# Local attention in steps of four heads: wider scores and softmax, whole 128x128 transposes, new step lists

## What was changed

An attention step of scores, maximum, subtraction, exponential, sum and reciprocal takes four heads (768 columns) instead of two, so a unit has two such steps instead of four. The score tensor in PSUM is twice as wide in the same two banks; two probability buffers of four heads replace four of two heads. Normalisation on GpSimd and the transposes still go by two heads. The eight transposes of a step, each of 64 rows into one of two banks, become four of 128 rows, all into one bank, which alternates from step to step. All step lists are written anew; of these only the middle one is shown.

```diff
-        L_P = [c(2 * NTS * P).rearrange("p (v t n) -> p v t n", v=2, t=NTS) for _ in range(4)]
-        L_PK = [c(2 * 2 * NTS * QS).rearrange("p (r v t n) -> p r v t n", r=2, v=2, t=NTS) for _ in range(4)]
-        L_NM, L_SM, L_RS = [[c(2 * NTS) for _ in range(4)] for _ in range(3)]
+        L_P = [c(4 * NTS * P).rearrange("p (v m n) -> p v m n", v=2, m=2 * NTS) for _ in range(2)]
+        L_PK = [c(2 * NTS * P).rearrange("p (v t n) -> p v t n", v=2, t=NTS) for _ in range(4)]
+        L_NM, L_SM, L_RS = [[c(4 * NTS) for _ in range(2)] for _ in range(3)]
...
         ORDER = {
-            "pe": "0T0 1S0 2P0 0T1 2P1 0T2 2P2 0C0 2P3 0T3 1S1 0C1 2P4 2P5 1S2 2P6 2P7 1S3 2P8 2P9 1T0 2S0 1T1 3P0 3P1 "
-                  "1T2 1C0 1T3 3P2 1C1 3P3 2F0 2S1 2F1 3P4 2F2 3P5 2F3 2S2 3P6 2F4 3P7 2F5 2F6 3P8 2S3 3P9 2F7",
-            "act": "0F6 0X2 1P8 1P9 0X3 0T0 2P0 0T1 2P1 0T2 1X0 2P2 2P3 0D0 0T3 2R 2P4 2P5 1X1 2P6 2P7 1X2 2P8 2P9 1T0 "
-                  "1X3 0D1 1T1 3P0 1T2 3P1 1T3 1D0 3P2 1D1 3P3 3R 2X0 2F1 3P4 3P5 2X1 2F3 2F4 3P6 3P7 2F5",
-            "dve": "1E1 1S3 1E2 2S0 1E3 3P0 3P1 3P2 3P3 2F0 4N 2F2 2S1 2F3 2E0 2S2 2F4 2E1 2F5 2F6 2S3 2E2 2F7 2E3 3S0 "
-                  "4P0 4P1 4P2 4P3 3S1 3E0 3S2",
-            "pool": "0X1 0X2 2P0 0X3 2P1 2P2 2P3 2K0 2K1 2K2 2K3 1X0 1X1 1X2 1X3 3P0 3P1 3P2 3P3 2F2 3K0 3K1 3K2 3K3 2X0",
+            "pe": "0T0 2P0 2P1 1S0 0T1 2P2 2P3 0T2 0T3 2P4 0C0 2P5 0C1 1S1 2P6 2P7 2P8 2P9 1T0 3P0 1T1 3P1 1T2 1T3 3P2 "
+                  "1C0 1C1 3P3 2F0 2S0 2F1 3P4 2F2 3P5 2F3 2S1 3P6 2F4 2F5 3P7 2F6 3P8 3P9 2F7",
+            "act": "0F6 1P8 0X1 1P9 2P0 2P1 2P2 0T0 0T1 2P3 0T2 0T3 2R 1X0 2P4 2P5 0D0 2P6 2P7 1X1 2P8 2P9 1T0 0D1 3P0 "
+                   "1T1 1T2 1T3 3P1 3P2 1D0 1D1 3P3 3R 2F1 2X0 3P4 3P5 2F3 2F4 3P6 2F5 3P7",
+            "dve": "1E0 1S1 1E1 3P0 3P1 3P2 3P3 2F0 2S0 2F2 2F3 2E0 4N 2F4 2F5 2S1 2F6 2F7 2E1 4P0 4P1 4P2 4P3 3S0",
+            "pool": "0X1 0X2 0X3 2P0 2P1 2P2 2P3 2K0 2K1 2K2 2K3 1X0 1X1 1X2 1X3 3P0 3P1 3P2 3P3 2F2 3K0 3K1 3K2 3K3 "
+                    "2X0",
         }
...
-        SCORES = PS[:, S_BANK:S_BANK + 2, 0:NTS * QSPAN].rearrange("p v (t z) -> p v t z", t=NTS)
-
-        def seen(n):
-            return L_P[n][:, :, :, WIN:P]
+        SCORES = PS[:, S_BANK:S_BANK + 2, 0:2 * NTS * QSPAN].rearrange("p v (m z) -> p v m z", m=2 * NTS)
+
+        def seen(j):
+            return L_P[j][:, :, :, WIN:P]
+
+        def seen_pair(n):
+            return L_P[n // 2][:, :, n % 2 * NTS:(n % 2 + 1) * NTS, WIN:P]
 
         def by_query(x):
-            return x.rearrange("p (v t o) -> p v t o", v=2, o=1).to_broadcast([P, 2, NTS, QSPAN])
+            return x.rearrange("p (v m o) -> p v m o", v=2, o=1).to_broadcast([P, 2, 2 * NTS, QSPAN])
+
+        def by_query_pair(x, n):
+            return x.rearrange("p (v m o) -> p v m o", v=2, o=1)[:, :, n % 2 * NTS:(n % 2 + 1) * NTS, :].to_broadcast([P, 2, NTS, QSPAN])
 
         def proj_bank(j):
             return PROJ + j % 2
...
                 k = 4 * u + n
                 if what == "S":
 
-                    if k:
-                        pe.wait_ge(p_max, 2 * k)
+                    if u or n:
+                        pe.wait_ge(p_max, 2 * (2 * u + n))
                     for v, r in ((0, 0), (1, 1), (0, 1), (1, 0)):
-                        pe.matmul(PS[sub(r, QS), S_BANK + v, 0:NTS * QSPAN], IDB[half(v), half(v)], Q_BANDS[half(v), b or r, :],
-                                  start=True, stop=False, skip_group_check=True)
+                        bands = Q_BANDS[half(v), b or r, :, :].to_broadcast([QS, 2, NTS * QSPAN])
+                        pe.matmul(PS[sub(r, QS), S_BANK + v, 0:2 * NTS * QSPAN].rearrange("p (m z) -> p m z", m=2), IDB[half(v), half(v)],
+                                  bands, start=True, stop=False, skip_group_check=True)
                     if n == 0:
                         pe.wait_ge(p_tev, NJ * (u + 1))
-                    for t in range(NTS):
+                    for m in range(2 * NTS):
                         for v, r in ((0, 0), (1, 1), (0, 1), (1, 0)):
-                            k0 = b * TS + t * P + r * QS
-                            mm = pe.matmul(PS[sub(r, QS), S_BANK + v, sub(t, QSPAN)], L_QT[half(v), 4 * g + n, k0:k0 + QS],
-                                           L_KT[half(v), 4 * g + n, k0:k0 + QSPAN], start=False, stop=t == NTS - 1, skip_group_check=True)
+                            h, k0 = 4 * g + 2 * n + m // NTS, b * TS + m % NTS * P + r * QS
+                            mm = pe.matmul(PS[sub(r, QS), S_BANK + v, sub(m, QSPAN)], L_QT[half(v), h, k0:k0 + QS],
+                                           L_KT[half(v), h, k0:k0 + QSPAN], start=False, stop=m == 2 * NTS - 1, skip_group_check=True)
                     mm.then_inc(p_s, 1)
                 elif what == "T":
 
                     pe.wait_ge(p_nrm, k + 1)
-                    if k:
-                        pe.wait_ge(p_pte, k)
+                    if k > 1:
+                        pe.wait_ge(p_pte, k - 1)
                     for c in range(2 * NTS):
-                        for r in range(2):
-                            mm = pe.transpose(PS[:, PT_BANK + r, sub(c, QS)], L_P[n][half(r), c // NTS, c % NTS, :], IDF[half(r), half(r)])
+                        mm = pe.transpose(PS[:, PT_BANK + k % 2, sub(c, P)], L_P[n // 2][:, c // NTS, n % 2 * NTS + c % NTS, :], IDF[:, :])
                     mm.then_inc(p_pt, 1)
                 elif what == "C":
 
...
                                 for v in range(2):
                                     values = (V_EARLY, V_OWN)[r][:, NTS * b + t, 8 * g + 4 * n + 2 * j + v, :]
                                     mm = pe.matmul(PS[half(v), PV_BANK + n, j * TS + t * P + r * QS:j * TS + t * P + (r + 1) * QS], values,
-                                                   L_PK[2 * n + j][:, r, v, t, :], start=True, stop=True, skip_group_check=True)
+                                                   L_PK[2 * n + j][:, v, t, sub(r, QS)], start=True, stop=True, skip_group_check=True)
                     mm.then_inc(p_pv, 1)
 
             through_units("pe", attend, lambda u, what, n: l1f_project(pe, u, what, n), lambda i, n: l1f_ff_tensor(pe, i, n),
...
             def attend(u, what, n):
                 k = 4 * u + n
                 if what == "X":
-                    act.wait_ge(p_max, 2 * k + 2)
+                    act.wait_ge(p_max, 2 * (2 * u + n) + 2)
                     act.activation(seen(n), seen(n), ACT.Exp).then_inc(p_exp, 1)
                 elif what == "T":
                     act.wait_ge(p_pt, k + 1)
                     if u > 0:
                         act.wait_ge(p_pv, 2 * (u - 1) + n // 2 + 1)
-                    act.activation(L_PK[n].rearrange("p r v t n -> p r (v t n)"), PS[:, PT_BANK:PT_BANK + 2, 0:2 * NTS * QS],
-                                   ACT.Copy).then_inc(p_pte, 1)
+                    act.activation(L_PK[n].rearrange("p v t n -> p (v t n)"), PS[:, PT_BANK + k % 2, :], ACT.Copy).then_inc(p_pte, 1)
                 elif what == "D":
                     act.wait_ge(p_pv, 2 * u + n + 1)
                     c0 = 4 * (u % 2) + 2 * n
...
                 src = PS[:, proj_bank(j), :].rearrange("p (h n) -> p h n", h=4)
                 act.wait_ge(p_turn, NJ * u + j + 1)
                 if u >= 2:
-                    act.wait_ge(p_s, 4 * (u - 1))
+                    act.wait_ge(p_s, 2 * (u - 1))
                 act.activation(dst[:, 4 * g:4 * g + 4, t0:t0 + P], src, ACT.Copy).then_inc(p_tev, 1)
 
         def l1f_vector(dve):
...
             dve.wait_ge(p_pre, 4)
 
             def attend(u, what, n):
-                k = 4 * u + n
+                k = 2 * u + n
                 if what == "S":
                     dve.wait_ge(p_s, k + 1)
-                    dve.tensor_reduce(L_NM[n].rearrange("p (v t) -> p v t", v=2), SCORES, AX, ALU.max, negate=True).then_inc(p_max, 1)
+                    dve.tensor_reduce(L_NM[n].rearrange("p (v m) -> p v m", v=2), SCORES, AX, ALU.max, negate=True).then_inc(p_max, 1)
                     if u > 0:
-                        dve.wait_ge(p_pt, k - 3)
+                        dve.wait_ge(p_pt, 4 * (u - 1) + 2 * n + 2)
                     dve.wait_ge(p_max, 2 * k + 1)
                     dve.tensor_tensor(seen(n), SCORES, by_query(L_NM[n]), ALU.add).then_inc(p_max, 1)
                 elif what == "E":
                     dve.wait_ge(p_exp, k + 1)
-                    dve.tensor_reduce(L_SM[n].rearrange("p (v t) -> p v t", v=2), seen(n), AX, ALU.add).then_inc(p_inv, 1)
+                    dve.tensor_reduce(L_SM[n].rearrange("p (v m) -> p v m", v=2), seen(n), AX, ALU.add).then_inc(p_inv, 1)
                     dve.wait_ge(p_inv, 2 * k + 1)
                     dve.reciprocal(L_RS[n], L_SM[n]).then_inc(p_inv, 1)
 
...
             pool.memset(V_EARLY[0:64, 0, :, :], 0.0).then_inc(p_pre, 1)
             ln2_pool(pool, LN_L1F)
 
-            for n in range(4):
```

(11 more changed lines are left out.)

## What the kernel has to compute

```python
def local_attention(q, k, v):
    # windows of w = 32 queries; each sees its own 32 keys and the 32 before
    bk2, bv2 = (look(bk), look(bv))
    mask = (it < jb) | (it > jb + w) | (jb == -1)
    sim = jnp.einsum('bhwie,bhwje->bhwij', bq, bk2) * QK_SCALE
    sim = jnp.where(mask, -jnp.finfo(sim.dtype).max, sim)
    attn = jax.nn.softmax(sim, -1)
    out = jnp.einsum('bhwij,bhwje->bhwie', attn, bv2)
    return out.reshape(b, h, n, d)
for i in range(DEPTH):   # DEPTH = 6
    x = attn_layer(shift_tokens(x), Wqkv[i], q_scale[i], k_scale[i], Wo[i]) + x
    x = ffn_layer(shift_tokens(x), ln_g[i], ln_b[i], W1[i], b1[i], W2[i], b2[i]) + x
```

## The kernel as it stood

| what | value |
|---|---|
| median of three runs | 836.22 us (833.59 to 854.62) |
| the profiled execution's own time | 832.09 us |
| its span on the slowest core (core 4) | 830.2 us |
| spans of the cores | 823.0 to 830.2 us |
| mean granted TensorE clock, cores | 0.981 to 0.994 |
| TensorE matmuls busy | 765.8 us (92%) |
| VectorE busy | 571.1 us (69%) |
| ScalarE busy | 522.2 us (63%) |
| GpSimd busy | 366.8 us (44%) |
| chain that ended last, by engine | PE 60%, DVE 14%, ACT 10%, issue 10%, POOL 5% |

### Profiler output for the unedited kernel

The page is one execution under the profiler, slowest core; times in us unless marked ns, Lnnn a source line. Parts: engine busy times, 40 slices in busy tenths (PEclk is TensorE's granted clock), DMA queues, the critical chain, the costliest instruction groups (busy, mean ns, idle before and its releaser), DMA issues.

```text
span 830.2 us, 18503 instructions; the slowest of 8 cores (823.0 to 830.2 us)
## 1 busy us (share of the span) xinstructions
PE 765.8 (92%) x7183; PEld 520.7 (63%) x7184; DVE 571.1 (69%) x1172; ACT 522.2 (63%) x951; POOL 366.8 (44%) x469
## 2 busy tenths in 40 slices
PE   8999898899899999999999999999988999999998
PEld 6664476556565656565655656565666788765677
DVE  2869555788878887888788878887862534348332
ACT  1654323677777777777777777777773666525453
POOL 3044305675747475757575757575741000200000
PEclk9999998999999999999999999999996999999999
DMA  7600000211113111311132132212052100410000
GB/s 181 202 2 0 1 1 0 58 59 58 28 43 100 58 27 52 91 58 27 52 90 59 27 78 64 58 28 77 21 160 72 46 0 1 154 50 1 2 1 6
DMA packets 21553, 43.52 MB, mean 52 GB/s; under 512 B 7677, under 2 KB 10972, under 8 KB 20060
## 3 DMA queue, kind: packets, MB, share of 16 engines
q1 hardware_dynamic: 21468, 42.36, 17.7%
HBM read 31.21 MB, written 0.13 MB: 38 GB/s over the span
## 4 chain that ended last, share of the span: by engine, by line
PE 60%; DVE 14%; ACT 10%; issue 10%; POOL 5%; DMA 0%; DVEq 0%; ACTq 0%; SPq 0%; POOLq 0%
PE PS L1028 11%; PE PS L1005 6%; PE PS L1516 5%; PE PS L1527 5%; PE PS L160 4%; DVE ARENA L1200 4%; ACT L1079 2%; PE PS L1064 2%; PE PS L988 2%; ACT ARENA L1136 2%; PE PS L978 2%; PE PS L1037 2%; PE PS L1065 2%; POOL ARENA L1271 2%; PE PS L117 2%
## 5 line engine op out<-in xcount | busy, mean ns | idle before, releaser
L1271 POOL TENSOR_TENSOR ARENA<-ARENA 128x256 f32<-128x256 f32 x192 | 135.1, 728 | 77.0 <-DVE ARENA L1200 77.0
L1028 PE MATMUL PS<-WQKV,Y 128*128 128x512 f32 x288 | 154.1, 629 | 9.2 <-DVE ARENA L1200 5.8
L144 POOL TENSOR_TENSOR LN_R<-LN_S,NHALF 128x2 f32<-128x2 f32 (+1 forms) x32 | 21.5, 676 | 242.0 <-DVE LN_S L139 241.9
L1200 DVE TENSOR_TENSOR ARENA<-PS,ARENA 128x1024 f32<-128x1024 f32 x96 | 117.2, 1220 | 11.8 <-ACT ARENA L1122 11.7
L1258 POOL TENSOR_TENSOR ARENA<-ARENA 128x384 f32<-128x384 f32 x96 | 78.4, 827 | 63.3 <-DVE ARENA L1167 63.3
L1278 POOL TENSOR_TENSOR ARENA<-ARENA 128x512 f32<-128x512 f32 x96 | 97.1, 1042 | 4.5 <-ACT ARENA L1115 3.9
L1122 ACT ACTIVATE ARENA<-PS 128x512 f32<-128x512 f32 x96 | 57.3, 597 | 60.5 <-PE PS L1028 60.5
L1005 PEld LDWEIGHTS PS<-ARENA,MOEW 128*64 128x64 f32 x1536 | 51.0, 143 | 28.3 <-ACT ARENA L1084 27.0
L1547 ACT ACTIVATE ARENA<-PS,M_B 128x256 f32<-128x256 f32 x96 | 44.9, 473 | 35.9 <-PE PS L1516 35.8
L1084 ACT ACTIVATE ARENA<-PS 128x512 f32<-128x512 f32 x96 | 57.4, 597 | 13.6 <-PE PS L988 13.6
L1158 DVE TENSOR_REDUCE ARENA<-PS 128x4 f32<-128x384 f32 x96 | 52.0, 541 | 19.8 <-PE PS L978 19.0
(11 more groups left out here) (342 smaller groups left out, 1527.8 us busy)
## 6 DMA issues: line engine op xcount, KB each, us to landing
WQKV<-L1F_qkv SPq DMA_DIRECT2D x12, 768.0 KB, 5.0
MOEW<-MOEW SPq DMA_DIRECT2D x36, 256.0 KB, 3.3
MOEW<-L2F_w SPq DMA_DIRECT2D x4, 1024.0 KB, 7.3
MOEW<-L3F_w SPq DMA_DIRECT2D x4, 1024.0 KB, 6.0
WO<-L1F_wo SPq DMA_DIRECT2D x6, 512.0 KB
W<-L1F_w SPq DMA_DIRECT2D x6, 341.0 KB
MOEW<-MOEW SPq DMA_DIRECT2D x12, 128.0 KB, 3.2
MOEW<-L0F_g SPq DMA_DIRECT2D x1, 1024.0 KB, 9.3
```

What stands on the lines that cost most here:

```text
L1028: pe.matmul(PS[:, proj_bank(p), :], tokens(i % NS)[:, t * P:(t + 1) * P], W_QKV[:, g, q, :], start=True, stop=True).then_inc(p_proj, 1)
L1200: dve.tensor_tensor(L_T12[p % 2].rearrange("p k (h d) -> p k h d", h=8), raw, both, ALU.mult).then_inc(p_t12, 1)
L1271: ins = pool.tensor_tensor(qk[:, :, v, :], t1[:, :, v, :], t2[:, :, 1 - v, :], ALU.add)
```

## A guess before measuring

TensorE was taken to set the pace, busy 34.36 of 37.00 us in a stretch. Saving 1.4 idle us against some 0.8 more work gave 0.6 us for each of twelve stretches, 7 us off 836: 829 us, range 811 to 846.

## Measured

Run time went up by 2.4%.

The kernel became slower: 853.84 us (853.07 to 856.14) against 835.96 us, a ratio of 1.024 with a 95% interval of 1.0206 to 1.0275. The profiled execution's slowest core spans 851.3 us where it spanned 830.2, 21.1 us more.

What follows compares the result with a forecast made beforehand.

Steps and rivals of the forecast that it cites:

- the saving from idle time: On TensorE in local attention: 1.4 of its 2.64 us without work in a 37.00 us stretch would go.
- round trips of the score banks: Waits of TensorE at the score banks: two round trips instead of four would remove some; no separate size given.
- The saving on VectorE: Maximum, subtraction and sum in half as many, twice as wide instructions: some 20 us saved in all, 1.7 in a stretch.
- The extra work on TensorE: Some 0.8 us more TensorE work in a stretch, with transposes adding 0.9 at worst and band matmuls saving a little.
- the transposes' price: On TensorE: eight 64-row transposes take 0.38 us, four 128x128 ones 0.49; about 10 us more at worst over 96 times.
- The mask bands of the scores: Band matmuls on TensorE: halved in number and doubled in width, worth a few us at most.
- The strongest way to the other side: TensorE waits longer for maximum and subtraction, transposes come unhidden: 1.6 us more a stretch, 855 us; slower by over 2%: 0.13.
- a stretch of 37 us: Local-attention stretch of 37.00 us, taken as about one pass over a layer's 256 tokens; TensorE busy 34.36, without work 2.64.

## Afterwards

### Why the prediction was wrong

Forecast were 829 us in a range of 811 to 846; measured were 853.84 us, 2.4% slower. The main cause: the four-head steps lengthened the chain of the softmax, and TensorE waited for what came behind that chain on VectorE and ScalarE. In a pass, from one output projection to the next (40.9 us before, 43.0 after), TensorE's time without work rose from 3.1 to 6.1 us, while its work fell by 0.9. Over the ten passes in which the granted clock is full in both kernels it is without work 61.7 us instead of 30.8 and busy 367.5 instead of 377.9, which makes 20.5 of the 21.1 us by which the span grew. What shows that the loss goes with the long steps: with maximum, subtraction, exponential and sum taken over half of the columns in the changed kernel, order and waits unchanged, the kernel took 819 us, 34 us less by the ratios, 26.6 of them in the ten passes. The same halving in a kernel with the old two-head steps gave 1.0%, about 8 us, 5.5 of them in the ten passes. The load of VectorE is not the reason, as the changed kernel asks less of it in a pass (32.8 us against 33.9) and is slower. How much is the length of a step by itself, and how much the new order around it, is argued from the traces and not separated by a run.

The step that failed is the saving from idle time: "I take it that 1.4 of the 2.64 idle us go". It doubled, from 3.1 to 6.1 us in a pass. The forecast counted round trips of the score banks, two instead of four in a unit, and took fewer for better. But the chain that follows a score step got longer: maximum 0.54 to 0.93 us, subtraction 0.56 to 0.96, exponential 0.52 to 0.84, sum 0.55 to 0.95, together 2.2 to 3.7 us. And with two steps in a unit there is no third step to put between. In the old order of VectorE another step's maximum and subtraction stand between the subtraction of one step and its sums, so the exponential is covered at most places; in the new one sums follow their own subtraction at two places of a pass (as in `1S1 1E1`), and VectorE stands idle there for the exponential, 0.91 us each time; over the kernel this wait rose from 7.9 to 19.6 us. What stands behind these sums, and behind the long steps, in the order of VectorE and ScalarE comes late, and TensorE with it.

The saving on VectorE was sized well and was worth nothing: some 20 us were forecast for maximum, subtraction and sum, and their busy time fell from 158.1 to 136.2 us. It fell where VectorE had time to spare, as the forecast itself said; VectorE is busy 33 us in a pass.

The extra work on TensorE was not there. Forecast were 0.8 us more in a pass. The wide transposes alone left the pass at 40.9 us and TensorE's busy time at 37.75; the whole change took 0.9 us of work away. The forecast read the transposes' price from the start of one group to the start of the next (0.38 and 0.49 us), and such differences did not add up in the pass. The mask bands of the scores, called worth a few us at most, went from 26.7 us of busy time to 17.3, and the scores themselves, as many and as wide as before, from 50.0 to 40.6, which the forecast did not have. Group times are not exact prices, but the 10.4 us less of TensorE's work in the ten passes came with the four-head steps and not with the transposes.

The strongest way to the other side, 855 us, came within 2 us of the time, but not by its mechanism: it had TensorE wait at the score banks and for the transposes. The score matmuls' wait for VectorE's subtraction stayed small (0.9 us in two passes, 0.7 before), and the transposes cost nothing. The waits appeared at steps of other work that share the order of an engine with the long chain: projections behind copies behind an exponential (1.5 us a pass), and the last feed-forward matmuls behind a product behind a score step (1.0 us). Moving these steps one by one, or three together, gave back about 6 us at best by the ratios, with intervals that overlap that of the unmoved lists. One reason is that the long step then stood ahead of something else: with the score step behind the product, the projections' wait for the copies rose from 14.6 to 27.0 us over ten passes. Another is the clock: with the score step, the rope tables and the copies all moved, TensorE's time without work fell from 61.7 to 50.3 us over the ten passes, but in four of them, on the profiled core, its granted clock fell to 0.51 for 3.5 us soon after a wait of 2.3 us, which took some 6 us back, an estimate from cores with three and with four such falls.

One more step was off without harm: a stretch of 37 us was taken for a pass of TensorE; a pass is 40.9 us, of which it is without work 3.1 and not 2.64.

A smaller part of the loss has its own cause. The rope tables, four VectorE instructions in every second pass, were moved to a place where GpSimd is at work, and took 3.72 us instead of 1.43; passes with tables are 1.1 us longer than those without (43.5 and 42.4), while before they were 0.2 us shorter. Over five such passes that is some 6 us of the 21, an estimate: the tables were run at another place only together with other moves, where they took 1.42 us and delayed what stood behind them. It is no part of the 34 us, as the tables were about as slow with half of the columns, where passes with them were 1.6 us longer (41.1 and 39.5). Whether another order could hide four-head steps was not tried beyond the moves told here.

### What to carry to other kernels

Fewer and wider instructions on an engine that has time to spare shorten nothing by themselves; what decides is how long the chain through several engines becomes, and whether each engine's fixed order still has another piece of work to put into each gap of it. Before widening steps, add up the chain of one step (here 2.2 to 3.7 us) and look in the step lists for what covers each handover; with two steps in flight instead of four there may be nothing. If moving one late step makes the next one late, ask whether the chain is too long rather than the place wrong; and look at the granted clock of the stretch before reading what a move gave, as here a longer wait was followed by a lower clock.

### What the runs showed of the hardware

VectorE products with both operands in SBUF slow down beside GpSimd. The rope tables in the kernel before, in the kernel after, and with the three moves (columns: duration in ns, least, median, most):

```profile
L1182 DVE TENSOR_TENSOR ARENA<-ROPE,QKS x24: 416/419/426, 124.5 to 521.4; 128x256 f32<-128x256 f32 x24
```

```profile
L1188 DVE TENSOR_TENSOR ARENA<-ROPE,QKS x24: 385/1044/1266, 124.4 to 546.5; 128x256 f32<-128x256 f32 x24
```

```profile
L1188 DVE TENSOR_TENSOR ARENA<-ROPE,QKS x24: 411/418/1260, 126.8 to 552.0; 128x256 f32<-128x256 f32 x24
```

Placed beside GpSimd's multiplications, which take 1.04 us by themselves, the first of four takes 0.39 us and the other three 1.04 to 1.27 us each, as in four passes of five, about as long as one of those; placed in a gap of GpSimd, as before the change and after the moves, each takes 0.42 us. GpSimd's four multiplications took 4.46 us beside them instead of 4.04. The Trainium skill states the rule in "SBUF — State Buffer", section "Who interferes with whom": a VectorE instruction with two SBUF inputs contends with a GpSimd instruction that reads SBUF, not with one that only writes it, and the ports that they share are an exclusive lock. The trace agrees, with 1044 ns against 419 in the median; beside GpSimd's memsets near 125 us, which only write, the tables of the changed kernel took 415 to 424 ns. The projections' products, with one operand in PSUM, were not slowed: in the kernel before they took 1221 ns on average where GpSimd's additions ran beside them and 1217 ns where GpSimd was idle.

A group's busy time is no price: in the kernel with the wide transposes alone, the transposes' busy time rose from 44.8 to 59.5 us and TensorE's busy time in a pass did not change, while that of its neighbours fell (the projections from 154.1 to 150.7 us).
